# A graph network's node update pieces, placed between two products of the edge step

**Profile.** The page is one execution under the profiler, slowest core; times in us unless marked ns, Lnnn a source line. Parts: engine busy times, 40 slices in busy tenths (PEclk is TensorE's granted clock), DMA queues, the critical chain, the costliest instruction groups (busy, mean ns, idle before and its releaser), DMA issues.

```text
span 1398.0 us, 21239 instructions
## 1 busy us (share of the span) xinstructions
PE 1181.7 (85%) x4937; PEld 681.7 (49%) x4937; DVE 868.4 (62%) x2396; ACT 690.0 (49%) x1176; POOL 847.6 (61%) x739
## 2 busy tenths in 40 slices
PE   6968898889888987876998999899989998777356
PEld 4523333333333333764775577557756775444155
DVE  6667777777767775233567566755775677766302
ACT  1124444444444444013567566746675767766224
POOL 2067776776767674000667787777677877888810
PEclk9999999999999999886999999989999999988778
DMA  8478888888888884001566676666666766777661
GB/s 267 175 229 255 272 260 261 255 276 260 269 248 271 260 269 154 1 0 35 81 83 90 98 105 91 97 97 94 88 97 98 109 97 100 109 109 106 74 181 59
DMA packets 193781, 212.49 MB, mean 152 GB/s; under 512 B 40055, under 2 KB 166396, under 8 KB 192946
## 3 DMA queue, kind: packets, MB, share of 16 engines
q0 software_dynamic: 72576, 127.44, 45.0%
q1 hardware_dynamic: 118722, 82.08, 20.5%
q10 hardware_dynamic: 2416, 2.18, 0.6%
HBM read 157.41 MB, written 54.18 MB: 151 GB/s over the span
## 4 chain that ended last, share of the span: by engine, by line
PE 37%; POOL 20%; issue 19%; DMA 10%; DVE 8%; ACT 4%; POOLq 1%; SPq 0%; DVEq 0%; ACTq 0%
POOL slots L406 17%; PE bank L1194 12%; DMA acc_d<-slots,idx 5%; PE bank L1252 5%; PE bank L1248 5%; PE bank L1268 3%; PE bank L1188 3%; PE bank L1080 2%; DMA acc_d<-edges,idx 2%; POOL acc_d L442 2%; PE bank L1247 1%; POOL idx L402 1%; DMA slots<-P_d,idx 1%; DMA xT<-xT_in 1%; PE bank L1243 1%
## 5 line engine op out<-in xcount | busy, mean ns | idle before, releaser
L442 POOL DMA_INDIRECT acc_d<-slots,idx x216 | 341.8, 1582 | 221.5 <-ACT slots L589 149.4
L406 POOL DMA_INDIRECT slots<-P_d,idx x324 | 311.1, 960 | 143.2 <-issue 78.5
L1117 PE MATMUL bank<-w1e,ea 128*128 128x512 f32 x648 | 310.0, 617 | 58.4 <-DVE slots L807 52.5
L503 ACT ACTIVATE slots<-slots 128x512 f32<-128x512 f32 x324 | 198.8, 630 | 268.1 <-DVE slots L807 268.1
L807 DVE TENSOR_TENSOR slots<-slots,bank 128x512 f32<-128x512 f32 x324 | 207.3, 680 | 121.1 <-DMA slots<-P_d,idx 120.8
L1117 PEld LDWEIGHTS bank<-w1e,ea 128*128 128x128 f32 x648 | 113.7, 191 | 242.5 <-DVE slots L807 172.0
L442 POOL DMA_INDIRECT acc_d<-edges,idx x108 | 169.1, 1566 | 55.0 <-issue 33.1
L1252 PEld LDWEIGHTS bank<-slots 128*128 128x128 f32 x648 | 129.2, 199 | 63.0 <-issue 47.1
L1252 PE MATMUL bank<-slots 128*128 128x256 f32 x648 | 158.1, 388 | 1.7 <-DVE slots L964 1.7
L1194 PE MATMUL bank<-hT,big 128*128 128x256 f32 (+1 forms) x480 | 111.1, 373 | 1.8 <-DVE aggT L894 1.8
L1194 PE MATMUL bank<-aggT,big 128*128 128x256 f32 (+1 forms) x480 | 110.9, 373 | 0.0
(11 more groups left out here) (175 smaller groups left out, 1462.8 us busy)
## 6 DMA issues: line engine op xcount, KB each, us to landing
ea<-eaT_in SPq DMA_DIRECT2D x81, 256.0 KB, 4.5
key_row<-keys_d SPq DMA_DIRECT2D x162, 128.0 KB, 3.6
big<-gates_in SPq DMA_DIRECT2D x19, 328.0 KB
acc_d<-aggT SPq DMA_DIRECT2D x4, 1408.0 KB, 10.8
slots<-P_d,idx POOLq DMA_INDIRECT x324, 4.6
w1h<-dst_d SPq DMA_DIRECT2D x324, 8.0 KB
w1h<-G_d SPq DMA_DIRECT2D x324, 16.0 KB
big<-acc_d SPq DMA_DIRECT2D x20, 256.0 KB, 6.0
```

The costliest lines, as they stand in the source:

```text
L406: gp.indirect_dma_start(slots[:, CU * r + u, :], None, P_d[:, :], bass.IndirectOffsetOnAxis(ap=idx[:, r, u:u + 1], axis=0)).then_inc(gathe ...
L442: gp.indirect_dma_start(acc_d[j], bass.IndirectOffsetOnAxis(ap=idx[:, q, j:j + 1], axis=0), sums[q][:, j, :], None, compute_op=ALU.add).th ...
L503: s.activation(slots[:, CU * r + u, :], slots[:, CU * r + u, :], ACT.Relu).then_inc(c_relu, 1)
L1117: mm(banks[u][:, :], ea[:, r % 2, u * P:(u + 1) * P], w1e[:, :], start=True, stop=True).then_inc(c_e, 1)
```

**Starting point.**

| what | value |
|---|---|
| time, median of 3 (range) | 1396.25 us (1395.7 to 1397.43) |
| the profiled execution: its time, its span | 1399.87 us, 1398.0 us |
| busy of the span: PE, VectorE, ScalarE, GpSimd | 1181.7, 868.4, 690.0, 847.6 us |
| one step's sums (L1252, x8), radial product (L1243, x8) | 1.89, 0.42 us |
| one gate or candidate piece, two groups of L1194 x8 | 1.89 us each, overlapping a little |
| subtraction of the mean (L674), square (L473), reciprocal (L680) | 1.22, 1.06, 1.75 us |
| PE's idle time ahead of L1060, L1247, L1247, L1082, L1247 at the end of one chunk | 1.07, 1.07, 0.60, 0.89, 2.14 us |

**Computes.**

```python
# layer 0: gated update of the nodes
gi = agg @ W_ih.T + b_ih
gh = h @ W_hh.T + b_hh
r = sigmoid(i_r + h_r); z = sigmoid(i_z + h_z); n = tanh(i_n + r * h_n)
h_new = (1.0 - z) * n + z * h
x = x + h + batch_norm(h_new)
h = relu(layernorm(x))
# layer 1: edge messages
hs, hv = xs @ w_in2f_s, xv @ w_in2f_v          # the node table, gathered by edge
hid = softplus(f_ij @ W1 + b1) - log(2)         # radial features
Wf = (hid @ W2 + b2) * rcut_ij[:, None]         # filter
edge = products of s, v, Yr and Wf              # messages
agg = segment_sum(edge, idx_i)
...
```

**Change tried.** PE's node pieces of a step are issued after the radial product of that step and ahead of its filter product; before, they came after the sums. The lists of VectorE, ScalarE, GpSimd and SyncE, the semaphores and the plan of the pieces are the same.

```diff
@@ def step(it, q) of PE
                     pe.wait_ge(e_f[q], 16 * (g // 2) + 16)
                     need(pe, e_max, g)
                     hidden_product(q, e_hid)
+                for c, kind, j in PLAN.get(it, []):
+                    node_part(c, kind, j)
                 g = it + 1
                 if inside(g):
                     pe.wait_ge(e_hs, g + 1)
...
                     for k in range(2):
                         need(pe, e_out, 2 * g - 1 + k)
                         equal_sums(q, k, e_st)
-                for c, kind, j in PLAN.get(it, []):
-                    node_part(c, kind, j)
```

**Predicted.** PE was taken to set the pace. New waits of 22.1 us a chunk less 3.6 gave 18.5, four times 74 us, with 3 us allowed for the lower clock: 1471 us, range 1448 to 1490.

**Outcome.** New time over old: 1.093, so slower.

The changed kernel takes 1526.53 us (median of 4 runs, 1522.55 to 1529.2) against 1396.16 us before: 130.4 us longer, a ratio of 1.093 with a 95% interval of 1.0905 to 1.0955. It is slower, as forecast, but by 130 us and not by 75, and outside the stated range of 1448 to 1490 us.

A forecast was written before the change was run, and what follows sets the result against it.

The forecast's parts named there:

- The four hand-overs: New PE waits per chunk for mean (8.4 us), variance (about 4.0), table (6.3) and first candidate (3.4): 22.1 us.
- the clock: PE products running at the lower clock because PE idles more: 3 us allowed.
- The return: PE's existing waits at the chunk's end, 1.07, 1.07, 0.60 and 0.89 us, go or move: 3.6 us a chunk.
- net waits: New PE waits less those that go or move: 18.5 us a chunk, four times, 74 us.
- The place itself: Node pieces on PE ahead of their step's filter product and expansion: claimed to add and remove no work.

**Why the direction was right and the size was wrong.**

**What made the kernel slower.** PE now asks for the results of VectorE and ScalarE one step too early. On PE the node pieces stood at the end of a step, and those of VectorE and ScalarE at the end of theirs. The change put PE's pieces ahead of their step's filter product and expansion, while the other two engines still do theirs behind the messages that need them. A piece that needs the answer to the piece of the step before therefore asks one filter product, one expansion and one round of sums too early. With PE's pieces in the new place, but always those of the step before, the kernel took 1408.49 us against 1398.09: without the offset of one step, 10 us are left of 130. So the offset is the main cause, shown by a run. The loss came in two parts, 78.2 us of added waits in the edge loop (147.3 against 69.1), and products at the lower clock behind them, at least 43 us: with the waits filled by products whose results nobody reads, the kernel took 1483.85 us.

**The four hand-overs: right in mechanism and size.** A hand-over is a result that another engine must deliver before PE's next piece. The prediction gave the mean 8.4 us, the variance 4.0, the table 6.3 and the first candidate 3.4 us a chunk, read off as the distance from the end of an expansion to the end of the VectorE or ScalarE operation waited for. The trace shows up to 8.2, 3.8, 6.4 and 3.4 us, and in four chunks 32.6 + 15.0 + 25.3 + 12.7 = 85.6 us against the forecast 88. The 4.0 us of the variance are a small slip of the sum: its own terms, 3.6 + 1.2 + 1.1 less the 2.1 us that PE still works, give 3.8, as measured.

**The term that failed: the clock.** The prediction allowed 3 us in all for products at the lower clock. The busy time of PE rose by 54.6 us, though it makes the same products. With the waits filled, PE's products other than the fillers were busy for 1192.1 us and not 1236.3, so 44.2 us of the 54.6 go with the waits; the rest is of the size of what the new place costs (below). In the trace the granted clock is 1.00 ahead of an 8.2 us wait for the update, and 0.51 in the 5.9 us behind it; the mean takes 3.78 us and not 1.99. Behind a wait of 3.79 us the clock was 0.50 as well. Filling the waits brought back 42.7 us, and the 1483.85 us that the kernel then took lie inside the stated range. The Trainium skill, TensorE: Matmul & The Clock Gate, in "Part 1: The HAM clock gate", says that "the default state is throttled, and activity releases the throttle"; the trace agrees, with 0.51 behind the idle stretch and 1.00 from about 938 us, with PE at work in between. The order of the size could have been had from the trace before: behind the 2.14 us wait at 908.53 us, the filter product's second part, expansion and sums took 2.08, 1.91 and 2.64 us, against 1.12, 1.02 and 1.89 in an ordinary step, 2.6 us more. Four long waits a chunk and four chunks make 16 times that, about 42 us, as an estimate. That it comes so near is partly chance: in the changed kernel the products behind the 8.2 us wait at 932.15 us took 2.7 us longer than at the full clock, those behind the 6.4 us wait at 959.22 us 4.6 us, and behind the table the kernel before had its slow products already.

**Two waits that were missed.** In three of the four chunks the plan has one step with the last gate of a feature block and the candidate of the next, and then the next block's first gate at the head of the following step. That gate needs the sigmoids of the block before, and waits 3.7 us for them, 11.1 us in all. Among the gates and candidates the prediction had taken only the first candidate for such a piece. And the later table delays ScalarE's copy and store of it, SyncE's queue waits for the store before it loads the next chunk's node rows, and the radial features queued behind come late: waits for that load went from 6.2 to 20.9 us. With mean, variance and table alone put one step later on PE it was 12.2 us, so 8.7 of the 14.7 us hang on these three pieces; that it is the store of the table is read off the lists and not tested by itself. With all pieces one step later it was still 10.9 us, so 4.7 us come with the new place.

**The return was underestimated.** The prediction took 3.6 us a chunk, 14.4 us in all, off the waits that PE had before. The filter product's waits for the hidden sum (VectorE's last operation on its input) fell by 25.9 us, and those of mean and table had been 7.3 us: 33.2 us. A piece right ahead of the filter product lets the hidden sum finish. This and the two missed waits nearly cancel, so that the forecast 74 us of net waits lies near the measured 78.2 by some luck; what put the time out of the range is the clock, with the 10 us of the new place beside it.

**The place itself.** The prediction said that the place adds no work. There is a cost, about 10 us (1408.49 against 1398.09 us with the offset taken away): a step with one gate piece takes 7.96 us and not 7.77. The trace shows the piece's first eight parts at 1.99 us behind the radial product, 1.89 behind the sums, and a radial product that starts 1.82 us behind the start of the sums, where the gate piece started at 1.73.

**What to carry to other kernels.**

When work is moved on one engine of a pipelined loop, count for each item how many steps its inputs are made ahead of it on the other engines' lists: an offset of one step is worth more than the place within the step. Write down the distance from a fixed event to the end of each producer; it gave the four waits to within 0.3 us. Then price each new wait of PE twice, for the idle time and for the products behind it, with the stretch behind a wait that the trace already has; it gives the order of the cost and not its exact size.

**What the runs showed of the hardware.**

- Shorter waits than the long ones were followed by slower products too: behind 3.14 us the eight parts of a candidate took 3.19 us in place of 1.99, behind 3.79 us those of the variance 3.53. Useless products in the waits made this kernel 42.7 us faster.
- Where a product with 20 rows of weights stands between two of 128 rows, the step is about 0.2 us longer than where it stands between a 128-row product and the 3-row bias product. Its cause wasn't isolated.
